# One attention pipeline over both batches, with the second batch's prologue inside it

### What is the reference?

```python
x = x + mamba(layernorm(x))
x = x + ffn(layernorm(x))
x = x + attn(layernorm(x))
x = x + ffn(layernorm(x))

# attn
q, k, v = x @ Wq + bq, [x @ Wk + bk, pk], [x @ Wv + bv, pv]       # 16 heads of 16
scores = where(causal_mask, -inf, q k^T / 4)
topk_vals, topk_idx = top_k(scores, 64)
masked = full(-inf).at[topk_idx].set(topk_vals)
out = (softmax(masked) v) @ Wo + bo

# ffn: 8 experts of rank 16 on a shared base, the 2 best of each token
w, idx = top_k(softmax(x @ Wr + br), 2)
a = gelu(x @ W1 + b1 + 2 * (x A1_e^T) B1_e^T);  ca = a * combine
out = ca.sum(experts) @ W2 + combine.sum * b2 + 2 * (ca A2_e^T) B2_e^T
```

### What does the change do?

The 32 groups of both batches go through one pipeline of 39 steps. Each batch has its own operands (batch 1's stand in the feed-forward run 1's activation buffer, and the activations of run 2 in batch 0's operands). Run 1's pieces go two to a step into steps -1 to 7, batch 1's prologue into steps 8 to 14 in the two banks 6 and 7, batch 0's finish into step 21 to 22, run 2's pieces into steps 23 to 35. GpSimd and VectorE take up a piece's work after the rest of the step, the second piece's a step later. `lift_rows` comes one group earlier on GpSimd. The moments are taken without turning the queries to tokens: products stay in their layout and are summed by matmuls with a block pattern; the key sums come with the eviction of the keys; the standard deviation is taken by GpSimd with a power of 64 columns instead of ScalarE's square root.

```diff
+LAG = 4
+STEPS = range(-1, GROUPS + LAG + 2)
+def pieces():
+    first, second = {k: None for k in STEPS}, {k: None for k in STEPS}
+    for n in range(FRONT, 18):
+        (second if n % 2 else first)[-1 + (n - FRONT) // 2] = (1, n)
+    for n in range(18, 22):
+        (second if n % 2 else first)[6 + (n - 18) // 2] = (1, n)
+    first[23], second[23], first[24], first[25] = (2, 0), (2, 1), (2, 2), (2, 3)
+    for n in range(FRONT, 18):
+        (first if n % 2 else second)[25 + (n - FRONT + 1) // 2] = (2, n)
+    for n in range(18, 22):
+        (first if n % 2 else second)[32 + (n - 17) // 2] = (2, n)
...
+        ops = [operands(big, little, 0), operands(F.aT, F.aT, 1)]
...
+            def squares(b, m):
...
+                pe.matmul(bank(b, m + 1), ops[b].gram[:, m % KT, :], ops[b].qT[:, m, :], start=True,
+                          stop=True).then_inc(s_u, 1)
+            def moments(b):
+                pe.wait_ge(s_prod, (b + 1) * QT)
...
+                        pe.matmul(out[:, t, 0, half, :, odd], ops[b].qT[:, m, cols], ops[b].k_sum[:, half, :],
+                                  start=True, stop=True, skip_group_check=True)
+                        last = pe.matmul(out[:, t, 1, half, :, odd], ops[b].prod[m][:, cols], T.blocks[:, 0:P:SLOT],
+                                         start=True, stop=True, skip_group_check=True)
...
+            def own_first(k):
+                if k == 9:
+                    turn(1)
...
+                elif k == 21:
+                    turn_heads(0)
+                elif PIECE1[k]:
...
+                    tensor_slot(F, pe, *PIECE1[k])
...
-            for b in range(BATCH):
-                project(b)
-                moments(b)
-                for k in steps(b):
-                    ahead, late = mine(b, k + 1), mine(b, k - LAG)
...
+            for k in STEPS:
+                ahead, late = valid(k + 1), valid(k - LAG)
+                if ahead:
+                    scores(k + 1, (0, 1))
+                own_first(k)
+                if late:
+                    across_tail(k - LAG)
+                    across(k - LAG, (0, 1))
...
+                if late:
+                    values(k - LAG, (0, 1))
+                    values(k - LAG, (2, 3))
+                own_second(k)
+            turn_heads(1)
+            finish(1)
...
             def first_thresholds(b):
...
-                pool.tensor_scalar(sd[:, :, :], sd[:, :, :], 1e-20, None, ALU.max).then_inc(s_var, 1)
-                pool.wait_ge(s_sd, b + 1)
...
+                link(pool.tensor_scalar(A.var, A.var, 1e-20, None, ALU.max))
+                link(pool.tensor_tensor(A.mean2, A.var, T.half[:, 0:TPB].unsqueeze(2).to_broadcast([P, TPB, AH]), ALU.pow))
+                link(pool.tensor_tensor(A.var, A.var, A.mean2, ALU.mult))
...
+            for k in STEPS:
+                if valid(k - 3):
+                    find_rank(k - 3)
+                if valid(k - 1):
+                    pool.wait_ge(s_c1, k * GH)
+                    secant(k - 1)
+                if valid(k):
+                    pool.wait_ge(s_c0, (k + 1) * GH)
+                    newton(k)
+                if valid(k - 2):
+                    lift_rows(k - 2)
+                for r, n in waiting(k):
+                    gpsimd_slot(F, pool, r, n)
+                if k == 8:
+                    norm.gpsimd(pool, 1)
+                    constants(1)
+                elif k == 14:
+                    first_thresholds(1)
+                elif k == 22:
                     F.pool_rstd(pool, 2)
```

More of the change, by code:

```diff
@@ L690, in buffers, with act @@
         self.wT = sb("wT", [P, 2, SEQ])
-        self.aT = sb("aT", [P, 2, FT, SEQ])
+        self.aT = sb("aT", [P, 2 * FT * SEQ])
+        own = [self.aT[:, i * SEQ:(i + 1) * SEQ] for i in range(2 * FT)]
+        self.home = [own, own, own, own]
+    def act(self, r, s, f):
+        return self.home[r][s * FT + f]
     def x_tile(self, r, t):
@@ L951 @@
 RUNS = [WIDE, PAIR, PAIR, WIDE]
-FRONT, LAST_SLOT = 4, 22
+FRONT = 4
+GROUPS = BATCH * TPB * (AH // GH)
+LAG = 4
[11 more added lines that the diff above has]
+        (first if n % 2 else second)[32 + (n - 17) // 2] = (2, n)
+    return first, second
+PIECE1, PIECE2 = pieces()
 def tensor_hidden(F, pe, r):
@@ L1079, in attention @@
[L1079 to L1081 removed]
+        k_col = sb("k_col", [P, BATCH, KT])
         y = sb("y", [P, YR, GH, WMAX])
[L1084 to L1089, removed]
+        F.home[2] = [big[:, i * SEQ:(i + 1) * SEQ] for i in range(BIG // SEQ)] + [T.xnT[:, 1, k, :] for k in range(KD)]
@@ new lines, in operands, with take @@
+        def operands(wide, small, b):
+            A = Tiles()
+            at = [0]
+            def take(flat, size):
+                at[0] += size
+                return flat[:, at[0] - size:at[0]]
+            A.qT = take(wide, QN).rearrange("p (m s) -> p m s", m=QT)
+            A.kT = take(wide, KN).rearrange("p (m s) -> p m s", m=KT)
+            A.v = take(wide, VN).rearrange("p (t half odd u c) -> p t half odd u c", t=TPB, half=KT, odd=2, u=HPT)
+            A.v_tail = take(wide, VN)[0:TAIL, :].rearrange("p (t half odd u c) -> p t half odd u c", t=TPB, half=KT,
+                                                           odd=2, u=HPT)
+            at[0] = at[0] if wide is small else 0
+            A.shift, A.thr0, A.gain = (take(small, PER).rearrange("p (t h) -> p t h", t=TPB) for _ in range(3))
+            A.k_end = take(small, EN).rearrange("p (m t u c) -> p m t u c", m=KT, t=TPB, u=GH)
+            A.k_sum = take(small, KT * HPT).rearrange("p (m u) -> p m u", m=KT)
+            A.k_col = k_col[:, b, :]
+            A.oT = A.qT[:, :, 0:DM].rearrange("p t (k c) -> p t k c", k=KD)
+            A.xa = A.qT[:, :, DM:2 * DM]
+            return A
@@ L1136, in attention @@
         s_gm = sem("gm")
-        s_qt = sem("qt")
-        s_qtok = sem("qtok")
-        s_qg = sem("qg")
+        s_v = sem("v")
+        s_vs = sem("vs")
+        s_u = sem("u")
+        s_prod = sem("prod")
+        s_mo = sem("mo")
         s_mom = sem("mom")
-        s_var = sem("var")
-        s_sd = sem("sd")
+        s_one = sem("one")
+        s_oa = sem("oa")
         s_thr0 = sem("thr0")
@@ L1225, in banks, with valid @@
             return ps[:, SC[u % 2], 0:scored(g)]
[L1227 to L1243, removed]
+        def valid(g):
+            return 0 <= g < GROUPS
@@ L1245, in _, with has_burst, bursts, bank @@
+        def has_burst(k):
+            return valid(k - LAG - 1) or (valid(k + 2) and apart(k + 2))
+        def bursts(k):
+            return sum(has_burst(i) for i in range(STEPS[0], k + 1))
+        def bank(b, i):
+            return ps[:, PAIRS[b] + i % 2, :]
+        def waiting(k):
+            return [piece for piece in (PIECE2.get(k - 1), PIECE1.get(k)) if piece]
         @block.tensor
         def _(pe):
[L1247 to L1277, removed]
-                    for m in range(KT):
[L1279 to L1282, removed]
+            def turn(b):
+                pe.wait_ge(F.s_x, (b + 1) * TPB)
+                norm.tensor(pe, b, PAIRS[b])
@@ new lines, in rows_in @@
+            def rows_in(b, i):
+                A, xT, n = ops[b], T.xnT[:, b, :, :], b * (KT + QT) + i
+                wt, m = (T.wk, i) if i < KT else (T.wq, i - KT)
+                if i < KT:
+                    pe.wait_ge(norm.ready, b + 1)
+                elif i < 2 * KT:
+                    pe.wait_ge(s_ktok, b * KT + i - KT + 1)
+                else:
+                    pe.wait_ge(s_qkT, n - 1)
+                for k in range(KD):
+                    last = pe.matmul(bank(b, i), wt[:, k, m * P:(m + 1) * P], xT[:, k, :], start=(k == 0),
+                                     stop=(k == KD - 1))
+                last.then_inc(s_qk, 1)
@@ new lines, in turn_keys, with gram_of @@
+            def turn_keys(b, i):
+                pe.wait_ge(s_qkT, b * (KT + QT) + KT)
+                for j in range(2):
+                    for m in range(KT):
+                        last = pe.transpose(bank(b, i)[:, j * DM + m * P:j * DM + (m + 1) * P],
+                                            ops[b].kT[:, m, (2 * i + j) * P:(2 * i + j + 1) * P], T.ident[:, :])
+                last.then_inc(s_kt, 1)
+            def gram_of(b):
+                pe.wait_ge(s_ktok, (b + 1) * KT)
+                pe.wait_ge(s_qkT, b * (KT + QT) + 5)
@@ new lines, in values_in @@
+            def values_in(b, i):
+                if i == 0:
+                    pe.wait_ge(s_qkT, (b + 1) * (KT + QT))
+                else:
+                    pe.wait_ge(s_gm, b + 1)
+                for j in range(2):
+                    t = 2 * i + j
+                    for k in range(KD):
+                        last = pe.matmul(bank(b, 1 - i)[:, j * DM:(j + 1) * DM], T.xnT[:, b, k, t * P:(t + 1) * P],
+                                         T.wv[:, k, :], start=(k == 0), stop=(k == KD - 1))
+                last.then_inc(s_v, 1)
@@ new lines, in turn_heads, with finish @@
```

(203 more changed lines are left out.)

491 lines of the change are left out of this document (183 added, 308 removed).

### Where does the old version spend its time?

The page is one execution under the profiler, slowest core; times in us unless marked ns, Lnnn a source line. Parts: engine busy times, 40 slices in busy tenths (PEclk is TensorE's granted clock), DMA queues, the critical chain, the costliest instruction groups (busy, mean ns, idle before and its releaser), DMA issues.

```text
span 987.6 us, 13776 instructions
## 1 busy us (share of the span) xinstructions
PE 776.4 (79%) x4004; PEld 480.2 (49%) x4004; DVE 595.4 (60%) x1774; ACT 443.6 (45%) x1242; POOL 409.1 (41%) x1203
## 2 busy tenths in 40 slices
PE   0858787769979868567878887997788879777998
PEld 0435534544556424234456564863344446555546
DVE  1545373635331499799998733227979899783233
ACT  0422151204113577857557432237778665642330
POOL 1123103313100277648676710016777866761040
PEclk9979797969989988778969768568787896876799
DMA  9000000000000000000000000000000000000000
GB/s 325 2 1 0 1 1 1 1 0 0 1 1 3 1 1 2 2 1 3 1 2 2 2 2 0 3 1 1 2 2 1 2 2 3 7 18 1 1 0 22
DMA packets 7114, 10.36 MB, mean 10 GB/s; under 512 B 1216, under 2 KB 5952, under 8 KB 7008
## 3 DMA queue, kind: packets, MB, share of 16 engines
q1 hardware_dynamic: 7008, 9.23, 2.7%
HBM read 8.13 MB, written 1.05 MB: 9 GB/s over the span
## 4 chain that ended last, share of the span: by engine, by line
PE 31%; POOL 20%; DVE 14%; issue 10%; ACT 4%; DVEq 0%; POOLq 0%; ACTq 0%
PE ps L798 5%; PE ps L766 3%; PE ps L783 3%; PE ps L1256 3%; PE ps L775 2%; DVE a_below L1844 2%; DVE a_below L1851 2%; POOL a_w L1682 2%; DVE a_m L1849 2%; POOL a_picked L1721 2%; DVE a_mb L1899 2%; POOL f_aT L849 2%; DVE a_y L1806 2%; PE ps L1308 1%; ACT a_junk L1545 1%
## 5 line engine op out<-in xcount | busy, mean ns | idle before, releaser
L1545 ACT ACTIVATE a_junk<-a_y,a_thr 128x516 bf16<-128x516 f32 (+3 forms) x384 | 211.2, 557 | 13.9 <-POOL a_thr L1666 8.7
L1326 PE MATMUL ps<-a_kT,a_qT 32*128 32x260 f32 (+3 forms) x256 | 61.4, 544 | 57.2 <-DVE a_y L1806 55.4
L1806 DVE TENSOR_SCALAR_CACHE_REDUCE a_y<-ps,a_shift 128x260 f32<-128x260 f32 (+3 forms) x128 | 66.4, 549 | 51.2 <-PE ps L1329 32.1
L775 PE MATMUL ps<-f_tm,b1l 128*128 128x512 f32 x128 | 73.9, 691 | 13.7 <-ACT f_aT L836 13.7
L849 POOL TENSOR_TENSOR f_aT<-f_aT,f_wT 128x512 f32<-128x512 f32 x32 | 41.8, 1315 | 97.1 <-ACT f_aT L836 96.9
L1567 ACT ACTIVATE a_prT<-ps 128x256 f32<-128x256 f32 (+3 forms) x128 | 48.9, 434 | 60.4 <-PE ps L1384 60.4
L798 PE MATMUL ps<-w2a,f_aT 128*128 128x256 f32 x256 | 67.0, 421 | 10.3 <-DVE x L945 7.9
L1545 ACT ACTIVATION_READ_ACCUMULATOR a_junk<-a_y,a_thr 128x1 f32 x384 | 74.0, 193 | 0.0
L783 PE MATMUL ps<-f_aT,w2a 128*128 128x512 f32 x128 | 67.4, 683 | 3.7 <-ACT f_aT L836 3.7
L766 PE MATMUL ps<-xnT,w 128*128 128x512 f32 x128 | 69.4, 674 | 0.5 <-ACT f_aT L836 0.5
L1844 DVE SCALAR_TENSOR_TENSOR a_below<-a_y,a_thr 128x260 f32<-128x260 f32 (+3 forms) x128 | 65.8, 554 | 1.6 <-DVE xn L1912 1.4
(11 more groups left out here) (278 smaller groups left out, 1569.9 us busy)
## 6 DMA issues: line engine op xcount, KB each, us to landing
w2a<-in_w2a SPq DMA_DIRECT2D x1, 1536.0 KB, 13.0
w_in<-in_w_in SPq DMA_DIRECT2D x1, 1288.0 KB, 9.5
x<-in_x SPq DMA_DIRECT2D x1, 1024.0 KB, 5.2
w<-in_w SPq DMA_DIRECT2D x1, 1024.0 KB, 12.1
out<-x SPq DMA_DIRECT2D x8, 128.0 KB, 1.7
w_out<-in_w_out SPq DMA_DIRECT2D x1, 512.0 KB, 10.7
b1l<-in_b1l SPq DMA_DIRECT2D x1, 512.0 KB, 13.1
wq<-in_wq SPq DMA_DIRECT2D x1, 512.0 KB, 8.5
```

The costliest lines, as they stand in the source:

```text
L775: pe.matmul(self.hidden_bank(r, f), T.b1l[:, f * P:(f + 1) * P], self.tm[:, s, :], start=False, stop=True, skip_group_check=True).then_inc ...
L1326: pe.matmul(banks(g, u), qT[own, mq, t * P:(t + 1) * P], kT[own, half, 0:top], start=True, stop=False, skip_group_check=True)
L1545: act.activation(junk[:, u % 2, 0:width(g)], y[:, g % YR, u, 0:width(g)], ACT.Sign, bias=bias(u), scale=-1.0, accum_out=out[:, g % 2, u:u ...
L1806: dve.tensor_scalar(y[:, g % YR, u, 0:scored(g)], banks(g, u), shift[:, t, h:h + 1], None, ALU.add, ALU.max, accum_out=ymax[:, g % YR, u:u ...
```

### What were the times without the change?

| what | value |
|---|---|
| time, median of 3 runs | 988.75 us (987.69 to 990.54) |
| the profiled execution's own time | 989.33 us |
| its span | 987.6 us |
| busy: TensorE (PE), VectorE (DVE), ScalarE (ACT), GpSimd (POOL) | 776.4, 595.4, 443.6, 409.1 us |
| granted TensorE clock, mean | 0.836 |
| first prologue / first pipeline | 287.9 to 333.1 / 333.1 to 582 us |
| second prologue / second pipeline | 592.7 to 660.8 / 660.8 to 901 us |
| last feed-forward run | 910.4 to 987.6 us |

### What did the forecast say?

No single engine was taken as the bound; a full step is a loop over engines. Terms of -40, -45, -7, +10, -8 and about +20 us sum to -70 us, giving 919 us, 8 times in 10 between 888 and 953 us.

### What happened to the run time?

Run time went down by 3.6%.

| kernel | time, median | against the kernel before, with a 95% interval |
|---|---|---|
| before, in the same runs | 989.64 us | |
| changed | 954.96 us (951.44 to 956.91, 4 runs) | 0.9644 (0.9621 to 0.9667) |

The change makes the kernel faster by 989.64 - 954.96 = 34.7 us, half of the 70 us that were forecast. The profiled execution took 956.17 us, with a span of 954.4 us.

A forecast was written before the change was run, and what follows sets the result against it.

The forecast's parts named there:

- Hiding the second prologue and the seam: Between the batches: fill and drain, second prologue and batch 0's finish go into one pipeline, -92 us together.
- the term for the feed-forward pieces in pairs: In the attention steps: two pieces a step load TensorE and ScalarE more, GpSimd waits less; net +10 us.
- those for the first prologue: In the first prologue: leaner moments -8 us, and the new power on GpSimd, about 11 us, on its path.
- seven steps of fill and drain: In the attention pipeline: 39 steps replace 46, the seven that go being cheaper than average; -40 us.
- the prologue: Batch 1's prologue, 68.1 us, goes into steps with room on TensorE but little on VectorE; 45 us saved.
- the first batch's finish: Batch 0's finish, between the two stretches of attention steps, hides in the one pipeline; -7 us.
- GpSimd would no longer wait for the gelu of its own step's piece: In the attention steps: GpSimd's 2.33 us wait for ScalarE's gelu goes, counted within the pieces' net +10 us.
- The leaner moments: In the first prologue: dropping the queries' transposes and ScalarE's square root saves 8 us of 45.2 us.
- The power of 64 columns: On GpSimd, first prologue's path and once in mid-pipeline: about 11 us each, about +20 us for both.

The follow-up runs named there:

- run 1: Not a follow-up kernel: a feed-forward run inside the kernel, whose pieces the change puts two to a step into steps -1 to 7; no time of its own given.
- run 2: Not a follow-up kernel: a later feed-forward run inside the kernel, whose pieces the change puts into steps 23 to 35; one to a step, the changed kernel took 958.55 us.

### Why was the prediction right in direction and too large?

The forecast was 919 us from a sum of -70 us; measured were 954.96 us, -34.7 us. Hiding the second prologue and the seam gave about what was forecast. What failed is the term for the feed-forward pieces in pairs (some +41 us by place instead of +10) and those for the first prologue (+4.0 + 10.8 = +14.8 us instead of -8 and some +10).

**The main cause: the second batch's prologue, and with it the seam between the batches, went into the steps of one pipeline.** With the same instructions in one pipeline but that prologue in a single lump at the end of a step, the kernel took 979.51 us: 24.6 of the 34.7 us were gone. The forecast gave -40 us for seven steps of fill and drain, -45 us for the prologue and -7 us for the first batch's finish, -92 us together. The trace has the seam: the time between the last group of one batch and the first of the next fell from 113.7 to 10.3 us, by more than that. But the steps that took the prologue in became longer: by 20.6 us between the marks of groups 7 and 15 (446.86 to 558.04 us before, 468.38 to 600.15 us in the changed kernel), 17.1 of them in the one interval with the second batch's moments (10.5 to 27.6 us). That leaves -103.4 + 20.6 = -82.8 us where -92 was forecast. The whole, from the first group to the last, fell by 70.3 us, and 10.5 us of those have another source (the branch, below).

**The step that failed first: two feed-forward pieces to a step, put at +10 us.** The 30 intervals between groups that aren't the seam grew by 33.1 us, although the exact search that fell out of one had shortened them by 10.5: 43.6 us of growth. Parted by place it is the 20.6 us of the steps with the prologue, 5.2 us in the seven intervals before them, where the pieces of run 1 stand in pairs, and 17.8 us in the second batch's fifteen, where those of run 2 do. What I left out is that the pieces also stand where nothing hides them. In the fill TensorE is busy for 20.82 of 21.80 us from the thresholds to the first group's mark, where it was busy for 11.18 of 13.80 before, so the stretch took 8.0 us more; the drain and finish took 10.1 us more. By place, then, some 5.2 + 17.8 + 8.0 + 10.1 = 41 us stand where +10 was forecast. Windows of the fill and of the drain with the finish, first of the kernel before, then of the changed one (stretch, length, busy us and count of TensorE, its weight loads, VectorE, ScalarE and GpSimd, granted clock, DMA, GB/s):

```profile
330.20:344.00 13.80, 11.18 (x38) 4.39 (x37) 5.65 (x21) 9.21 (x27) 3.40 (x12) 0.88 0.01 2
874.80:910.40 35.60, 27.43 (x199) 19.73 (x195) 16.61 (x61) 11.85 (x42) 10.95 (x41) 0.64 0.03 9
...
349.05:370.85 21.80, 20.82 (x58) 8.58 (x60) 6.87 (x23) 9.90 (x29) 4.60 (x13) 0.85 0.00 1
...
831.40:877.00 45.60, 39.17 (x277) 30.28 (x274) 18.46 (x60) 12.01 (x40) 11.04 (x39) 0.90 0.04 13
```

The chain that ended last runs through down projections of run 2 in that drain, 3.5 to 3.7 us each (start us, us, what):

```profile
835.92 3.69 PE ps L808 x16
...
840.04 3.45 PE ps L808 x16
...
847.44 3.65 PE ps L808 x16
...
851.52 3.45 PE ps L808 x16
```

With run 2's pieces one to a step the way from first to last group got 13.8 us shorter, the drain 19.9 us longer, and the time was the same within its interval (958.55 us). So the pairs of run 2 cost some 14 us in those steps, and one to a step doesn't win them back. Run 1's pairs were not tried alone.

The forecast set against the pairs that GpSimd would no longer wait for the gelu of its own step's piece. That wait did go, but GpSimd then waited for ScalarE's counts instead. Its waits from 330 to 905 us, first before (the gelu, with 11.3 us of it in the step of the exact search, then the counts), then in the changed kernel, where none for the gelu is left:

```profile
POOL f_aT L849 <- ACT f_aT L836: 32.0, 10, 11.3
POOL a_place L1711 <- ACT a_junk L1545: 20.2, 8, 5.6
POOL a_w L1673 <- ACT a_junk L1545: 9.9, 4, 3.6
...
POOL a_place L1856 <- ACT a_junk L1684: 43.6, 15, 7.7
POOL a_w L1817 <- ACT a_junk L1684: 24.6, 7, 5.9
```

The counts went from 20.2 + 9.9 = 30.1 to 43.6 + 24.6 = 68.2 us, so what was saved on the gelu came back there.

**The leaner moments were put at -8 us in the first prologue, and cost +4.0.** The +4.0 us is the way to GpSimd's first work on the moments, 39.5 us before and 43.4 after. From the first matmul on the gram matrix to that work it took 327.33 - 317.24 = 10.1 us before and 335.44 - 320.71 = 14.7 us after. The new moments do without the transposes of the queries, but 32 matmuls with only 4 columns each, two instructions apiece in the trace, stand in one row behind the last product. TensorE takes 10.5 us for them there (324.53 to 335.05 us), and 13.1 us in mid-pipeline. Windows of the changed kernel over their first half and second half in the first prologue, then over those of batch 1 in step 13 and the steps behind them:

```profile
324.53:328.20 3.67, 3.67 (x33) 3.67 (x33) 0.00 (x0) 0.00 (x0) 0.00 (x0) 1.00 0.05 14
328.30:335.00 6.70, 6.70 (x32) 6.65 (x32) 0.00 (x0) 0.00 (x0) 0.00 (x0) 0.50 0.00 0
...
552.90:566.00 13.10, 13.09 (x64) 13.09 (x64) 2.34 (x7) 2.81 (x8) 7.95 (x31) 0.52 0.01 2
566.00:580.00 14.00, 12.19 (x102) 9.36 (x101) 11.65 (x28) 6.80 (x18) 12.85 (x9) 0.59 0.00 1
580.00:610.00 30.00, 27.14 (x167) 15.94 (x167) 28.09 (x101) 20.22 (x80) 24.09 (x88) 0.51 0.01 2
```

The weight loads are busy as long as the matmuls: each of these loads 128 columns to pass 4. An instruction takes 3.67 / 33 = 0.11 us at the granted clock of 1.00 (2.4 GHz) and 6.70 / 32 = 0.21 us at 0.50 (1.2 GHz). I estimate that the lower clock cost 32 x (0.21 - 0.11) = 3.2 us of this, so that at the full clock too nothing of the -8 us would have been won. The Trainium skill, "TensorE: Matmul & The Clock Gate", section "LDWEIGHTS (loading the stationary operand)", says that a load costs by its columns and not by the contraction, and its formula gives, as an estimate, 128 / 1.2 = 107 ns for 128 columns; that agrees with the 0.11 us here at the full clock, and at half clock the trace's 0.21 us decides. In mid-pipeline the moments hold the step: done twice, they added 13.5 us to the kernel and 13.6 us to the interval of that step.

**The power of 64 columns was priced well and placed half wrong.** The forecast had 11 us for it and about +20 us for both batches. It takes 10.55 us. GpSimd's timeline of the changed kernel, the first prologue and step 14:

```profile
336.70 10.55 POOL L1793 TENSOR_TENSOR a_y<-a_y,half 128x64 f32<-128x64 f32 x1
...
566.65 0.29 POOL L1790 TENSOR_TENSOR f_t<-f_t 128x64 f32<-128x64 f32 x1 [3.72 <-DVE f_t L1954]
...
567.90 10.56 POOL L1793 TENSOR_TENSOR f_t<-f_t,half 128x64 f32<-128x64 f32 x1
```

In the first prologue it lies on the path, where the forecast had some 10 of its 20 us: the way from the moments to the thresholds went from 2.8 to 13.6 us. With ScalarE's root in both places the kernel took 943.63 us, 11.3 us less. In step 14 it cost some 1.6 us, because the engines wait there for TensorE anyway: with the root ready after 0.37 us the interval was still 26.0 us instead of 27.6. Putting the root back brings its table load, 1.28 us in the trace; the Trainium skill ("ScalarE activation tables: per-element evaluation and per-set limits", section "What a function is on this engine") gives 1283 ns for it, which agrees.

**What I didn't look for: a branch on data.** The kernel before ran its exact search for one head, 11.3 us on VectorE; the changed kernel never does. With that search left out, the kernel before took 982.0 us, 7.6 us less. This part of the gain belongs to no term of the forecast and is luck: without it the forecast would have been missed by more. So 24.6 and 7.6 us of the 34.7 are shown each by a run; the two weren't tried together. That the new moments give a first threshold with which this head is found is the likely reason, and wasn't tried.

Left open: what causes the longer steps beyond what the three runs on the lump, the doubled moments and run 2's single pieces show (the 41 us and 20.6 us above are parted by place), and what the steps would gain if the clock in them rose, which was granted at 0.83 and 0.82 between the first and last marks of the two batches before and at 0.77 in the changed kernel.

### What carries over to other kernels?

When a serial stage is hidden in a pipeline, price three places apart: the seam that goes, the steps that take its work, and the fill and drain, where what is moved stands bare. A row of small operations in the queue of one engine is a serial stage again, wherever it is put. Compare also which data-dependent branches run in both traces, before a gain is put down to the order of the work.

### What did the runs show of the hardware that was not expected?

- TensorE's granted clock fell from 1.00 to 0.50 in the middle of matmuls of 4 columns that kept it and its weight loads busy without a gap (3.67 of 3.67 us at 1.00, then 6.70 of 6.70 us at 0.50). In the steps behind batch 1's moments it stayed low with TensorE busy for 27.14 of 30 us (0.51). In the kernel before, the stretch with the queries' transposes and moments ran at 1.00 in the first prologue and, with no gap, at 0.50 in the second:

```profile
316.00:326.00 10.00, 9.62 (x86) 9.30 (x86) 5.11 (x13) 3.67 (x5) 0.00 (x0) 1.00 0.00 1
...
633.00:650.00 17.00, 17.00 (x87) 17.00 (x85) 7.47 (x18) 3.53 (x6) 0.00 (x0) 0.50 0.00 0
```

- A power on GpSimd has nearly the same price a column at 4 and at 64 columns: 0.541 us for one and 1.039 us for four in the kernel before, 10.55 us for 64, which is (1.039 - 0.541) / 3 = 0.166 and (10.55 - 0.541) / 63 = 0.159 us a column. A plain product of the same 64 columns (the line at 566.65 us above) took 0.29 us.
